# LayerNorm rows behind attention finished on VectorE instead of on ScalarE and GpSimd

### Which function is being tuned?

```python
gate = jax.nn.sigmoid(out @ gate_w + gate_b)
attn = out * gate @ out_w
x = _ln(src + attn, n1_g, n1_b)      # (x - m) / sqrt(v + eps) * g + b
xr = x.reshape(-1, d)
logits = xr @ moe_gate_w + moe_gate_b
top_v, top_i = jax.lax.top_k(logits, 2)
wts = jax.nn.softmax(top_v, axis=-1)
chosen = jnp.max(top_i, axis=-1)
```

### Which lines change?

The scaling by the root and the bias become one VectorE step for each tile, `(xr * rstd) + n1b`, that writes `src_sb`. ScalarE's `normalize` and GpSimd's `bias` go, with their semaphore. On VectorE the order of a step's tasks changes as well: `slots`, then the new `normalize`, then `route`.

```diff
--- before.py
+++ after.py
@@ -1291,7 +1291,7 @@
         gate_psum, th_ready, og_ready, y_psum, y_ready = (sem("gate_psum"), sem("th_ready"), sem("og_ready"),
                                                           sem("y_psum"), sem("y_ready"))
         stats_done, ln_stats, var_done, rstd_ready = sem("stats_done"), sem("ln_stats"), sem("var_done"), sem("rstd_ready")
-        yg_ready, yn_ready, xr_ready = sem("yg_ready"), sem("yn_ready"), sem("xr_ready")
+        yg_ready, xr_ready = sem("yg_ready"), sem("xr_ready")
         topi_done, routed, marked, rank_psum = sem("topi_done"), sem("routed"), sem("marked"), sem("rank_psum")
         counted, pads_ready, filled, delta_ready, exp_ready = (sem("counted"), sem("pads_ready"), sem("filled"),
                                                                sem("delta_ready"), sem("exp_ready"))
@@ -1346,17 +1346,11 @@
                     par = c % 2
                     pool.wait_ge(ln_stats, CT * (c + 1))
                     if c >= 2:
-                        pool.wait_ge(yn_ready, CT * (c - 1))
+                        pool.wait_ge(xr_ready, CT * (c - 1))
                     nc.gpsimd.tensor_tensor(var[par][:], mv[par][:, :, 1], eps_pow[:, 0], ALU.add).then_inc(var_done, 1)
                     pool.wait_ge(var_done, c + 1)
                     nc.gpsimd.tensor_tensor(rstd[par][:], var[par][:], eps_pow[:, 1], ALU.pow).then_inc(rstd_ready, 1)
-
-                def bias(c):
-                    par = c % 2
-                    pool.wait_ge(yn_ready, CT * (c + 1))
-                    nc.gpsimd.tensor_tensor(src_sb[:, CT * c:CT * (c + 1)], xr[par][:], bc(n1b[:], 1, [P, CT, D]),
-                                            ALU.add).then_inc(xr_ready, 1)
-                    pool.wait_ge(xr_ready, c + 1)
+                    pool.wait_ge(rstd_ready, c + 1)
 
                 def scatter(c, first):
                     pool.wait_ge(slots_ready, c + 1)
@@ -1373,7 +1367,6 @@
                         (src_rows[:, :, D:ROW].bitcast(i32), [[P, TILES], [0, ROW - D]], 0, 1))):
                     nc.gpsimd.iota(dst, pattern, base=first, channel_multiplier=step, **exact).then_inc(constants_made, 1)
                     pool.wait_ge(constants_made, i + 1)
-                pool.wait_ge(loaded, 16 * 5)
 
                 def scatter_second(c):
                     scatter(c, CT // 2)
@@ -1381,7 +1374,7 @@
                 def scatter_first(c):
                     scatter(c, 0)
 
-                steps((invert, 0), (scatter_second, -4), (bias, 0), (scatter_first, -3))
+                steps((invert, 0), (scatter_second, -4), (scatter_first, -3))
                 pool.wait_ge(scattered, 16 * TILES)
 
             @block.scalar
@@ -1405,13 +1398,6 @@
                         act.wait_ge(lg_psum, c)
                     nc.scalar.activation(xrT[:], xps[:], ACT.Copy).then_inc(xrT_ready, 1)
 
-                def normalize(c):
-                    act.wait_ge(rstd_ready, c + 1)
-                    act.wait_ge(yg_ready, CT * (c + 1))
-                    for t in range(CT):
-                        nc.scalar.activation(xr[c % 2][:, t], xr[c % 2][:, t], ACT.Copy,
-                                             scale=rstd[c % 2][:, t:t + 1]).then_inc(yn_ready, 1)
-
                 def first_half(c):
                     evacuate_outT(c, 0)
 
@@ -1423,7 +1409,7 @@
                         act.wait_ge(gbh_made, 1)
                     gate(c)
 
-                steps((first_half, 3), (biased_gate, 2), (evacuate_xrT, -1), (second_half, 3), (normalize, 0))
+                steps((first_half, 3), (biased_gate, 2), (evacuate_xrT, -1), (second_half, 3))
                 fill_behind(act, range(1, E8, 2))
                 act.wait_ge(delta_ready, 1)
                 nc.scalar.activation(delta[:], delta[:], ACT.Exp).then_inc(exp_ready, 1)
@@ -1462,11 +1448,16 @@
                     dve.wait_ge(ln_stats, CT * (c + 1))
                     if c == 0:
                         dve.wait_ge(loaded, 16 * 5)
-                    if c >= 2:
-                        dve.wait_ge(xr_ready, c - 1)
                     for t in range(CT):
                         nc.vector.scalar_tensor_tensor(out=xr[c % 2][:, t], in0=y[c % 2][:, t], scalar=mv[c % 2][:, t, 0:1],
                                                        in1=n1g[:], op0=ALU.subtract, op1=ALU.mult).then_inc(yg_ready, 1)
+
+                def normalize(c):
+                    dve.wait_ge(rstd_ready, c + 1)
+                    dve.wait_ge(yg_ready, CT * (c + 1))
+                    for t in range(CT):
+                        nc.vector.scalar_tensor_tensor(out=src_sb[:, CT * c + t], in0=xr[c % 2][:, t], scalar=rstd[c % 2][:, t:t + 1],
+                                                       in1=n1b[:], op0=ALU.mult, op1=ALU.add).then_inc(xr_ready, 1)
 
                 def route(c):
                     dve.wait_ge(lg_psum, c + 1)
@@ -1517,7 +1508,7 @@
                 dve.wait_ge(constants_made, CONSTANTS)
                 dve.wait_ge(gate_loaded, 32)
                 nc.vector.tensor_scalar(gbh[:], gb[:], 0.5, None, ALU.mult).then_inc(gbh_made, 1)
-                steps((residual, 0), (apply_gate, 1), (moments, 0), (center, 0), (route, -2), (slots, -3))
+                steps((residual, 0), (apply_gate, 1), (moments, 0), (center, 0), (slots, -3), (normalize, 0), (route, -2))
                 count = lps[:, 4 * CT * E8:4 * CT * E8 + E8]
                 dve.wait_ge(counted, 1)
                 nc.vector.tensor_tensor(pad_i[:], count, base[:], ALU.add).then_inc(pads_ready, 1)
@@ -1586,7 +1577,7 @@
                         last.then_inc(y_psum, 1)
 
                 def transpose_xr(c):
-                    pe.wait_ge(xr_ready, c + 1)
+                    pe.wait_ge(xr_ready, CT * (c + 1))
                     if c >= 1:
                         pe.wait_ge(xrT_ready, c)
                     for t in range(CT):
```

### What did one profiled run look like?

One profiled execution on the slowest core, in us unless ns is written; L12 is line 12 of the kernel. 1 busy time (PEld: TensorE's weight loads), 2 busy tenths in 40 slices (PEclk: granted clock), 3 DMA queues, 4 the chain that ended last, 5 costly groups with the idle time before them and its releaser, 6 DMA issues. The chain is left out here.

```text
span 2006.4 us, 30050 instructions
## 1 busy us (share of the span) xinstructions
PE 1703.1 (85%) x10580; PEld 805.3 (40%) x10580; DVE 1256.7 (63%) x2123; ACT 962.7 (48%) x1803; POOL 598.9 (30%) x645
## 2 busy tenths in 40 slices
PE   5899799899999999999997966996088996239996
PEld 3466454222222222222222653774054663125554
DVE  5344358788888888888860774664874545661221
ACT  2432245488888888888885422443342332102110
POOL 4300063242221121121121373665660002021533
PEclk8899999899999999999998977998588997658998
DMA  5000059532222322222102422222300004310542
GB/s 141 1 2 1 19 167 304 198 75 39 39 39 38 64 50 38 39 39 39 39 2 98 153 81 79 65 66 73 96 1 1 1 1 140 126 33 15 140 108 32
DMA packets 112677, 134.51 MB, mean 67 GB/s; under 512 B 18480, under 2 KB 88496, under 8 KB 112272
## 3 DMA queue, kind: packets, MB, share of 16 engines
q1 hardware_dynamic: 101824, 114.20, 20.8%
q0 software_dynamic: 9552, 17.83, 3.7%
q10 hardware_dynamic: 1152, 0.54, 0.1%
HBM read 78.47 MB, written 53.93 MB: 66 GB/s over the span
## 5 line engine op out<-in xcount | busy, mean ns | idle before, releaser
L892 DVE TENSOR_REDUCE sa_mhalf<-sa_a 128x2 f32<-128x1024 f32 x512 | 604.3, 1221 | 84.4 <-PE sa_a L1104 82.7
L1037 ACT ACTIVATE sa_e<-sa_b 128x512 f32<-128x512 f32 x683 | 383.4, 601 | 76.9 <-PE sa_b L1137 76.9
L1147 PE MATMUL sa_b2o<-sa_e,sa_v 128*17 128x512 f32 x2048 | 269.7, 598 | 0.0
L1037 ACT ACTIVATE sa_e<-sa_b2o 128x512 f32<-128x512 f32 x341 | 205.0, 601 | 40.6 <-PE sa_b2o L1137 40.6
L1137 PE MATMUL sa_b<-sa_q,sa_k 112*128 112x512 bf16 x468 | 163.4, 388 | 2.7 <-ACT sa_e L1037 2.7
L840 POOL TENSOR_TENSOR sa_rden<-sa_o_rows,sa_minus_one 128x16 f32<-128x16 f32 x32 | 93.0, 2908 | 178.1 <-ACT sa_o_rows L1020 178.1
L213 DVE TENSOR_REDUCE xa_mx<-xa_rows 128x16 f32<-128x1024 f32 x64 | 78.3, 1224 | 100.2 <-PE xa_rows L445 100.2
L1104 PE MATMUL sa_a<-sa_k,sa_q 48*128 48x512 bf16 x704 | 113.3, 389 | 13.2 <-DVE sa_mhalf L892 13.2
L829 POOL CAST sa_negm<-sa_neg 16x128 bf16<-16x128 f32 x32 | 9.4, 293 | 348.7 <-issue 338.9
L360 ACT ACTIVATE xa_pT<-xa_cols 128x1024 f32<-128x1024 f32 x64 | 62.1, 1022 | 84.5 <-PE xa_cols L477 84.5
L1137 PEld LDWEIGHTS sa_b<-sa_q,sa_k 112*128 112x128 bf16 x468 | 40.6, 97 | 151.2 <-ACT sa_e L1037 134.4
(11 more groups left out here) (345 smaller groups left out, 3066.3 us busy)
## 6 DMA issues: line engine op xcount, KB each, us to landing
k_parts<-sa_parts SPq DMA_DIRECT2D x96, 128.0 KB, 2.2
tc_w<-in_L_ffn_W SPq DMA_DIRECT2D x24, 512.0 KB
sa_q<-q_parts SPq DMA_DIRECT2D x44, 192.0 KB, 5.4
sa_k<-k_parts SPq DMA_DIRECT2D x44, 192.0 KB, 5.8
q_parts<-sa_parts SPq DMA_DIRECT2D x16, 384.0 KB
ex_xg<-expert_in SPq DMA_DIRECT2D x39, 132.0 KB
v_groups<-sp_vt SPq DMA_DIRECT2D x8, 544.0 KB, 4.6
sa_v<-v_groups SPq DMA_DIRECT2D x16, 272.0 KB, 7.6
```

The lines of the kernel that those rows point to most:

```text
L892: nc.vector.tensor_reduce(mhalf[a % 2][:, half, head:head + PAIRED + 1:PAIRED, t], aps[a_slot(use)][:], axis=X, op=ALU.max).then_inc(a_use ...
L1037: nc.scalar.activation(ex[(KT * n + kt) % (LAG + 1)][:, head], bps[use % 3], ACT.Exp, scale=SCALE).then_inc(b_used, 1)
L1147: last = nc.tensor.matmul(ops[32 * head:32 * head + VW], vs[s][:, kt, head], ex[(KT * n + kt) % (LAG + 1)][:, head], start=(kt == 0), stop ...
```

### How long did it take before?

| | |
|---|---|
| time, median of 3 runs | 1999.68 us (1997.29 to 2002.81) |
| profiled execution | 2008.15 us, span 2006.4 us |
| busy share of the span | TensorE 85%, VectorE 63%, ScalarE 48%, GpSimd 30% |
| stretch 1120 to 1190 us (70 us) of the stage | TensorE 57.63, VectorE 56.67, ScalarE 28.01, GpSimd 42.49 us busy, granted clock 0.92 |
| stretch 1190 to 1206 us (16 us), the stage's tail | TensorE 8.41, VectorE 8.73, ScalarE 1.02, GpSimd 10.33 us busy, granted clock 0.50 |
| scaled copies on ScalarE | 32 of 514 ns, from 1113.4 to 1184.9 us |
| bias additions on GpSimd | 8 of 2354 ns, from 1115.1 to 1186.2 us |

### What was expected?

The prediction took VectorE as nearly the limit in a middle step of the stage. Terms +2 - 2 - 1.5 gave about -1.5 us, so 1998.2 us, range 1993.5 to 2004, within 0.3% at 0.80.

### Faster or slower?

About level: a run takes 0.39% less time than it did.

| | before | after |
|---|---|---|
| time, median | 1999.68 us (11 runs, 1994.37 to 2002.81) | 1991.08 us (11 runs, 1986.77 to 1995.18) |
| ratio | | 0.9961, 95% interval 0.9951 to 0.9971: 5.8 to 9.8 us less |
| profiled execution's span | 2006.4 us | 1989.4 us |

The two spans lie 17 us apart, twice the timed difference. A second profile of the kernel before (in the experiments) shows why: 13 us of the first one were lost far behind the change, in that execution alone. The stretch ahead of the stage differs as well, from 1104 to 1110 us in the eight profiles, though its code is the same.

What follows compares the result with a forecast made beforehand.

Steps and rivals of the forecast that it cites:

- +2 us for VectorE's added work: Middle of the stage: 1.7 us added a step, about 0.96 hidden in a wait; three steps grow 0.75 us each.
- -2 for stalls that go: Two small VectorE steps stopped by GpSimd's addition: 2.7 us back twice, against 1.7 added in each; -2 us.
- -1.5 for the new order of its tasks: Stage's tail: slots ahead of the next chunk's routing come some 2 us sooner, part is lost; -1.5 us.
- the root of the variance was there in time: VectorE's new scaling: the root should be there by then, so no new wait for GpSimd was expected.
- lost to the pads: Tail: part of the slots' 2 us is lost because filling the pads waits for the count, leaving -1.5 us.
- The strongest other way: VectorE pays 1.7 us in all eight steps, stalls move to GpSimd's scatters: +14 less 3, about 2011 us; slower 0.09.

### Why the prediction missed a gain of 0.4 per cent

The forecast was 1998.2 us and no change that can be told: +2 us for VectorE's added work, -2 for stalls that go, -1.5 for the new order of its tasks. Measured were 1991.08 us against 1999.68, ratio 0.9961 (0.9951 to 0.9971). Below, the stage is `attention_out`, times inside it are us from the start of its first residual step, and chunks are counted from 0. Routing picks the expert of each token of a chunk, slots are the rows that these tokens get in the experts' buffer, and pads are the rows filled in behind them. The kernel before was profiled twice, the changed kernel and five variants of the two once each: eight profiles.

**The main cause.** VectorE's new order in the tail sets the gain: the slots of an older chunk ahead of the routing of the next. With this order alone the kernel took 1994.96 us, ratio 0.9981. With the moved work alone it took 2000.53 us against 1999.05, ratio 1.0000. Both together gave 0.9961. The order brings the slots of chunk 6 forward by 5 us (98.2 to 93.1 us from the stage's first residual), and the last eight scatters hang on these slots. Half of it can be read off VectorE's rows where it has waited for TensorE's ranks of chunk 6. Before, it goes on with the routing of chunk 7, and only then with the slots of chunk 6:

```profile
1199.27 0.19 DVE L1475 TENSOR_TENSOR at_logits<-ao_lps,ao_br 128x32 f32<-128x32 f32 x1 [3.31 <-PE ao_lps L1617]
...
1201.66 0.19 DVE L1497 TENSOR_TENSOR ao_place<-ao_lps,ao_base 128x32 f32<-128x32 f32 x1
```

After, the slots follow that wait at once, where they came 2.4 us behind it before:

```profile
1197.83 0.19 DVE L1488 TENSOR_TENSOR ao_place<-ao_lps,ao_base 128x32 f32<-128x32 f32 x1 [3.32 <-PE ao_lps L1608]
```

The other 2.6 us are the earlier start of TensorE's routing of chunk 6, told below. The moved work is worth nothing by itself, but it clears GpSimd's list, so that all of the 5 us arrives: the last scatter starts at 102.3 us instead of 107.4, where the order alone brings it to 103.7.

**What held.** VectorE is the limit in the middle, and the added step costs less than its 1.67 us, since VectorE had waited for TensorE's banks before. Forecast were +2 us, 0.75 in each of three middle steps. At VectorE's last gate step, one step ahead of the last residual, the moved work alone had lost 1.9 us (65.7 against 63.8), in three steps of 0.4, 0.5 and 1.0. With the new order it was only 1.2, as the slots then stand between the centering and the scaling and a gap of 0.22 us a step is gone; VectorE never idles there, and a step takes 10.73 us where most took 10.5. In the changed kernel the root of the variance was there in time, as expected. Also forecast were -2 us for two small steps of VectorE that GpSimd's addition had stopped, net of the added work in these two chunks. One had taken 2.92 us for one instruction (1175.36 to 1178.28), the other 3.50 for four; they took 0.19 and 0.75 again, and with the moved work alone the two steps of the pipeline took 0.9 us less each. So the moved work comes to 0.1 us at the slots of chunk 4 (85.2 against 85.1), as forecast. That the additions were the cause is shown: put back as useless work, they made a step of 0.17 us take 1.37 to 1.76 us in six chunks, the stage 8.1 us longer and the kernel some 10 us slower. The addition that the step of 2.92 us ended with, in the kernel before:

```profile
1175.88 2.35 POOL L1357 TENSOR_TENSOR sm_src<-ao_xr,ao_n1b 128x1024 f32<-128x1024 f32 x1
```

The Trainium skill, SBUF — State Buffer, section "Who interferes with whom", says that a VectorE instruction with two inputs in SBUF contends with a GpSimd instruction that reads SBUF, and that one with at most one SBUF input, outside the modes that use two ports, does not. The trace agrees on both: the step held to the end of the addition has two SBUF inputs (1.38 us for 0.17), and the residual, which reads PSUM and SBUF, kept its 0.69 us while an addition ran beside it. The timeline of the kernel before has that addition, at the time of the residual that started at 1157.46 us:

```profile
1157.03 2.37 POOL L1357 TENSOR_TENSOR sm_src<-ao_xr,ao_n1b 128x1024 f32<-128x1024 f32 x1 [1.22 <-ACT ao_xr L1412]
```

**What failed: the last term, -1.5 us for the new order.** It was the smallest of the three and should have been the only large one: with the moved work, the order takes 4.8 us off the stage (116.4 to 111.6). Two steps of the argument were wrong.

- The slots of chunk 6 were taken to come 2 us sooner, the length of one routing that no longer stands ahead of them. That part held (2.4 us). But the same swap pays a second time, two steps of the pipeline earlier. TensorE's routing of chunk 6 waited 9.5 us, until the slots of chunk 4 had begun, and in VectorE's step of the last chunk those stood behind its routing of chunk 5; with the new order TensorE waits only for the first instruction of that routing and starts 2.6 us sooner (82.0 us against 84.6). With the moved work and the new order only behind that step, the slots of chunk 6 came at 95.8 us, 2.4 sooner than with the old; with that step too, at 94.0; with all steps, at 93.1, where the last 0.9 us come from the gap behind the centering and not from routing. In the middle of the stage most of this is hidden, as VectorE does both tasks before it comes to the next residual, whichever goes first.
- Part of the gain was taken as lost to the pads, whose filling waits for the count. The pads did come only 2.6 us sooner: the last is issued at 107.2 us before (second profile) and at 104.6 after. But the experts did not wait for them. In the first profile of before the last pad is issued at 109.8 us, 2.6 later than in the second, and the experts start no later (116.4 against 116.9). Over all eight profiles the first expert transpose follows the last scatter by 9.0 to 10.1 us and the last pad by 6.5 to 9.7. The longest of the first, 10.1, is with the order alone; why some 0.8 us more pass there than after (9.3) was not tested.

**The rest of the time.** Between the second profile of before and the one after, the end of the program moves by 6.9 us, counted from the stage's first residual: 5.3 by the first expert transpose, 0.3 in the first expert tiles, 1.1 in the second cross-attention, and 0.2 in the rest. The cross-attention's share has no cause that was tested; that stretch is the longest of all eight profiles in the second of before (238.1 us, the others 235.7 to 237.2). By the first profile of before the stage's part is 4.8 us. So the stage explains 4.8 to 5.3 us of a timed gain of 5.8 to 9.8, and where the rest comes from is not shown. One candidate is TensorE's granted clock in the first expert tiles. Between the two profiles compared it has little part: from the first transpose to the first output matmul it is 14.6 us before and 14.3 after. But in the first profile of before it is 16.4, and how often each kernel takes the long way was not counted.

**The strongest other way** was a loss of 11 us, with the added 1.7 us paid in all eight steps and the stalls moved to the scatters. It did not come: three steps had the room of TensorE's wait, the first three had idle time to spare, and a scatter beside the new step took 1.16 us instead of 0.96 in a list with room.

### What carries over to other kernels?

In a software pipeline, look for the order of tasks within a step where the pipeline drains: what costs next to nothing in the middle, because the engine does all its tasks anyway, is paid in full at the end, and here a second time at the engine that waited for it. Follow the chain that ends last (here slots, routing matmuls, slots, scatters) back through two or three rounds before pricing a swap as the length of one task. And test the parts of a change on their own: here one half was worth 0.2 per cent, the other nothing, and both 0.4.

### What did the runs show of the hardware that was not expected?

- The clock can hide a gain of 2 us in a single profile. The expert stage starts at the granted clock of 0.50, and when it rises differs: from the first transpose to the first output matmul it took 16.4 to 16.6 us in four profiles and 14.3 to 14.6 in the other four. The same kernel, the one before, has both (16.4 and 14.6). Two kernels whose expert stages started 1.8 us apart (112.6 and 114.5 us) ended alike at 886.9 us, the first with 16.6 us there and the second with 14.4. No run shows what decides: the long time came with starts at 112.6, 116.4 (twice) and 119.6 us, the short one with 111.6, 113.8, 114.5 and 116.9.
- Where GpSimd's addition of 2.35 us overlaps a VectorE instruction with two inputs in SBUF, that one ends with the addition (1.37 to 3.06 us where it takes 0.17 to 0.19 alone), while the ones ahead of it keep their times. The longest of them started before the addition, while GpSimd still issued a scatter, and were held all the same: 1175.36 us against 1175.88 before, 1187.64 against 1188.30 with the order alone.
- One execution can lose 13 us far from any change: 57.2 us instead of 44.2 for the same stretch of the same kernel, some 8 of them in gaps between TensorE's small matmuls for which the profile shows no cause. One profile was not enough to say where the difference of two kernels lies.
